# Attention kernel: the row maxima are split into two parts before the TensorE transposes instead of after them

**Profiler page.** How to read it: one execution, slowest core, us unless ns; L and a number is a source line. 1 busy time by engine, 2 the same in 40 slices (tenths; PEclk the granted TensorE clock), 3 DMA queues, 4 the chain that set the end, 5 groups by cost and what they waited for, 6 DMA issues and landing times.

```text
span 246.4 us, 5822 instructions
## 1 busy us (share of the span) xinstructions
PE 226.8 (92%) x2321; PEld 150.1 (61%) x2321; DVE 169.5 (69%) x271; ACT 137.7 (56%) x268; POOL 108.8 (44%) x90
## 2 busy tenths in 40 slices
PE   6899988899979989999999999999999899899982
PEld 2388855565657654755775657558765565575552
DVE  7578879922898975657997649759965695941224
ACT  2513624367814363688625886694068447758940
POOL 6635998916621430043182160572580025199000
PEclk9999999999995997999999999999999999999997
DMA  6994400553052000002566100025036000001102
GB/s 196 358 352 147 122 0 14 190 196 124 0 187 72 8 0 3 5 3 82 170 203 207 37 0 5 3 71 187 6 121 221 4 8 3 1 8 43 45 3 85
DMA packets 15791, 21.49 MB, mean 87 GB/s; under 512 B 2068, under 2 KB 9236, under 8 KB 15764
## 3 DMA queue, kind: packets, MB, share of 16 engines
q1 hardware_dynamic: 14704, 19.54, 23.9%
q10 hardware_dynamic: 868, 1.05, 1.3%
q0 software_dynamic: 192, 0.52, 1.0%
HBM read 6.16 MB, written 2.10 MB: 34 GB/s over the span
## 4 chain that ended last, share of the span: by engine, by line
PE 70%; DVE 20%; issue 5%; ACT 2%; POOL 1%; DVEq 0%; ACTq 0%; POOLq 0%
PE o_ps L463 15%; PE ring_ps L574 10%; DVE rowmax L766 9%; PE ring_ps L546 9%; PE ring_ps L529 9%; PE ring_ps L510 8%; PE ring_ps L481 5%; PE ring_ps L473 5%; PE ring_ps L520 3%; PE ring_ps L614 3%; DVE rowmax L770 1%; PE ring_ps L560 1%; DVE stack_q L411 1%; PE ring_ps L619 1%; PE ring_ps L503 1%
## 5 line engine op out<-in xcount | busy, mean ns | idle before, releaser
L878 ACT ACTIVATE probs<-ring_ps 128x512 f32<-128x512 f32 x160 | 84.1, 616 | 24.2 <-PE ring_ps L481 18.4
L766 DVE TENSOR_REDUCE rowmax<-ring_ps 128x2 f32<-128x1024 f32 (+3 forms) x79 | 79.8, 1040 | 23.9 <-PE ring_ps L481 23.0
L546 PE MATMUL ring_ps<-stack_k,stack_q 62*128 62x512 f32 (+3 forms) x320 | 49.5, 381 | 6.2 <-DVE rowmax L766 4.4
L481 PE MATMUL ring_ps<-ident_bf,masks 64*128 64x64 bf16 (+1 forms) x704 | 47.0, 211 | 0.0
L574 PE MATMUL ring_ps<-stack_q,stack_k 64*128 64x128 f32 (+3 forms) x256 | 38.8, 366 | 2.7 <-DVE rowmax L766 1.5
L463 PE MATMUL o_ps<-probs,vaug 128*17 128x256 f32 (+3 forms) x496 | 36.8, 437 | 0.4 <-ACT probs L878 0.4
L546 PEld LDWEIGHTS ring_ps<-stack_k,stack_q 62*128 62x128 f32 x320 | 26.8, 194 | 15.8 <-issue 9.0
L481 PEld LDWEIGHTS ring_ps<-ident_bf,masks 64*128 64x128 bf16 x704 | 21.5, 97 | 16.9 <-issue 9.4
L574 PEld LDWEIGHTS ring_ps<-stack_q,stack_k 64*128 64x128 f32 x256 | 21.0, 188 | 10.7 <-issue 8.4
L510 PE MATMUL ring_ps<-xnT,wqk_sb 128*128 128x512 f32 x96 | 24.8, 403 | 2.1 <-DVE wqk_sb L722 1.1
L463 PEld LDWEIGHTS o_ps<-probs,vaug 128*17 128x17 f32 x496 | 12.9, 98 | 21.8 <-issue 16.4
(11 more groups left out here) (91 smaller groups left out, 275.2 us busy)
## 6 DMA issues: line engine op xcount, KB each, us to landing
stack_q<-parts SPq DMA_DIRECT2D x48, 128.0 KB, 2.6
stack_k<-parts SPq DMA_DIRECT2D x42, 128.0 KB, 2.6
probs<-factors SPq DMA_DIRECT2D x2, 1024.0 KB, 9.2
out<-result SPq DMA_DIRECT2D x8, 256.0 KB, 2.5
xbuf<-x SPq DMA_DIRECT2D x3, 512.0 KB, 8.3
xbuf<-x SPq DMA_DIRECT2D x2, 256.0 KB, 3.0
probs<-wqk ACTq DMA_DIRECT2D x2, 256.0 KB, 4.9
stack_k<-parts POOLq DMA_DIRECT2D x4, 128.0 KB, 3.9
```

The lines of the kernel that those rows point to most:

```text
L481: return pe.matmul(diagonal[:, :, half * ROWS:(half + 1) * ROWS], masks[rows, of_maxima, half, :], own, start=False, stop=(half == 1))
L546: pe.matmul(ps[:, s * width:(s + 1) * width], qk[b % 2][0][rows, h // SIDES, tile * P:(tile + 1) * P], qk[b % 2][1][rows, h // SIDES, 0:wi ...
L766: dve.tensor_reduce(of_both, keys, AX_X, ALU.max).then_inc(taken[kind], 2)
L878: act.activation(probs[:, chunk % PROB_SLOTS, :], ps[:, :], ACT.Exp, scale=float(HD) ** -0.5).then_inc(taken[kind], 1)
```

**Timings so far.**

- time, median of 2 runs: 250.65 us (248.72 to 252.58)
- time of the profiled execution: 248.21 us
- its span: 246.4 us
- granted TensorE clock, mean: 0.974
- TensorE (PE) busy: 226.8 us, 92%
- VectorE (DVE) busy: 169.5 us, 69%
- ScalarE (ACT) busy: 137.7 us, 56%
- chain that ended last: PE 70%, DVE 20%, issue 5%, ACT 2%

**Computes.**

```python
x = L0_attn_x
xn = _layernorm(x, axis=-1)
# attention of xn
qkv = xn @ Wqkv.T + bqkv
q, k = _rope(q), _rope(k)                       # rotary, per head
att = jnp.einsum('bhqd,bhkd->bhqk', q, k) * scale
att = jnp.where(causal, att, -jnp.inf)
att = jax.nn.softmax(att, axis=-1)
s = (att @ v) @ Wo.T + bo
# gate
g = _silu(jnp.einsum('btd,rde->bte', xn, factors) / math.sqrt(rank) + bias)  # summed over r
x = x + s * g
```

**Modification.** VectorE makes both parts from `rowmax` while queries are still on the partitions, with two instructions over 32 (or 16) elements a partition, into a new tile `max_parts`. TensorE transposes both parts at once into 16 (or 8) rows, one ScalarE copy takes them out, and the two DMAs follow. The VectorE instruction on 512 elements a partition that made the low part out of PSUM is gone. TensorE no longer waits on the count of the reductions but on `s_max_parts`, which VectorE raises when it gets to the step. The list of steps is as before.

```diff
-        shift = sb("shift", [UH, SHIFT_ROWS, T], F32R)
+        max_parts = sb("max_parts", [P, QT, SHIFT_ROWS * UH], F32R)
+        shift = sb("shift", [SHIFT_ROWS * UH, T], F32R)
...
+        def parts_of_max(kind, b, i):
+
+            return 1 if kind == "first_shift" else 1 + count("shift", b, i)
...
                 elif kind in ("first_shift", "shift"):
                     pairs = shift_pairs(kind, b, i)
-                    pe.wait_ge(taken["maxima"], count("maxima", b, (i * UG + pairs.stop // 2) * MAX_CHUNKS - 1))
+                    rows = SHIFT_ROWS * SIDES * (pairs.stop - pairs.start)
+                    pe.wait_ge(s_max_parts, parts_of_max(kind, b, i))
                     for t in range(QT):
-                        mm = pe.transpose(ps[0:SIDES * (pairs.stop - pairs.start), t * P:(t + 1) * P],
-                                          rowmax[:, t, i, SIDES * pairs.start:SIDES * pairs.stop], ident[:])
+                        mm = pe.transpose(ps[0:rows, t * P:(t + 1) * P], max_parts[:, t, 0:rows].bitcast(F32), ident[:])
                     mm.then_inc(done_pe[kind], 1)
...
                     dve.wait_ge(done_pe[kind], count(kind, b, i + 1))
-                    if b > 0 and i % (UG * MAX_CHUNKS) == 0:
-                        unit = i // (UG * MAX_CHUNKS)
-                        dve.wait_ge(done_pe["shift"], count("shift", b - 1, unit))
...
                 elif kind in ("first_shift", "shift"):
                     pairs = shift_pairs(kind, b, i)
-                    rows = slice(0, SIDES * (pairs.stop - pairs.start))
-                    dve.wait_ge(s_shift_high, count(kind, b, i) + (kind == "shift"))
-                    dve.scalar_tensor_tensor(out=shift[rows, 1, :], in0=ps[rows, :], scalar=-1.0,
-                                             in1=shift[rows, 0, :].bitcast(F32), op0=ALU.mult, op1=ALU.subtract
-                                             ).then_inc(taken[kind], 1)
+                    n = SIDES * (pairs.stop - pairs.start)
+                    dve.wait_ge(taken["maxima"], count("maxima", b, (i * UG + pairs.stop // 2) * MAX_CHUNKS - 1))
+                    made = parts_of_max(kind, b, i)
+                    if made > 1:
+                        dve.wait_ge(done_pe["first_shift"], 1)
+                    if made > 2:
+                        dve.wait_ge(done_pe["shift"], made - 2)
+                    found = rowmax[:, :, i, SIDES * pairs.start:SIDES * pairs.stop]
+                    dve.tensor_scalar(max_parts[:, :, 0:n], found, -1.0, None, ALU.mult).then_inc(s_max_high, 1)
+                    dve.wait_ge(s_max_high, made)
+                    dve.scalar_tensor_tensor(out=max_parts[:, :, n:2 * n], in0=found, scalar=-1.0,
+                                             in1=max_parts[:, :, 0:n].bitcast(F32), op0=ALU.mult, op1=ALU.subtract
+                                             ).then_inc(s_max_parts, 1)
...
-                    rows = slice(0, SIDES * (pairs.stop - pairs.start))
-                    act.activation(shift[rows, 0, :], ps[rows, :], ACT.Copy, scale=-1.0).then_inc(s_shift_high, 1)
+                    heads = SIDES * (pairs.stop - pairs.start)
+                    rows = slice(0, SHIFT_ROWS * heads)
+                    act.activation(shift[rows, :], ps[rows, :], ACT.Copy).then_inc(taken[kind], 1)
                     act.wait_ge(taken[kind], n)
                     stacked = s_first_shift if kind == "first_shift" else s_shift[b % PARITIES][i]
                     for r in range(SHIFT_ROWS):
                         act.dma_start(qk[b % PARITIES][0][shift_row(r), i * UP + pairs.start:i * UP + pairs.stop, :]
-                                      .bitcast(F32), shift[rows, r, :].bitcast(F32)).then_inc(stacked, 16)
+                                      .bitcast(F32), shift[r * heads:(r + 1) * heads, :].bitcast(F32)
+                                      ).then_inc(stacked, 16)
```

More of the change, by code:

```diff
@@ L340, in block_kernel @@
         s_first_shift = sem("first_shift_stacked")
-        s_shift_high = sem("shift_high_ready")
+        s_max_high = sem("maxima_high_ready")
+        s_max_parts = sem("maxima_parts_ready")
         s_shift = [[sem(f"shift_stacked{i}_{u}") for u in range(UNITS)] for i in range(PARITIES)]
```

**Effect.** The edit cost 8.6% of the run time.

The changed kernel took 270.44 us (median of 11 runs), the kernel before 248.8 us beside it (10 runs): a ratio of 1.086 (95% interval 1.081 to 1.091), some 21 us slower. Now and then an execution of a kernel is over 1.5% above its fastest one, at a lower granted clock; ratios leave these out, medians do not. The forecast direction was right, its 256.0 us and its range up to 260.0 us were far too low.

The account below looks back on a forecast made before the run. TensorE bounds the kernel (92% busy); delays 2.1 + 2.4 + 4 x 1.0 + 3 x 0.2 = 9.1 us, less about 2.5, add 6 us to about 250: 256.0 us, 8 times in 10 between 251.5 and 260.0.

Parts of the forecast that it names:

- VectorE's backlog: At the transposes: they used to overtake VectorE's queued work, now TensorE waits for it; 9.1 us of delay over nine groups.
- the reduction of the next batch near 125 us: Transposes that ran at 125.13 wait for VectorE's reduction ending at 126.71 and the pair, starting 2.1 us later.
- the rotary products near 174 us: Transposes that ran at 174.31 wait for VectorE, held by the rotary products until 176.29: 2.4 us later.
- the four places counted at 1 us each: Transposes near 43, 77, 149 and 198 us: timeline shows 1.2 to 2 us, partly taken up, so 1 us each.
- shorter VectorE work, earlier banks and slack in later ring waits: Across the kernel: these take about 2.5 us off the 9.1 us of delay, leaving 6 us more.
- The place counted as in time: Last group of transposes, one of three taken as served in time or nearly, at 0.2 us each.
- The price of a lone small instruction: VectorE's added pairs: from a small row of 0.25 us for 16 elements a partition, 0.5 us a pair.
- the removed VectorE instructions: Nine of 0.68 us; VectorE saves under 0.2 us a time, bank and DMA issue come 0.7 us sooner, little on chain.

**Why the prediction had the direction right and the size wrong.**

**The main cause of the measured outcome** is that TensorE's transposes now wait until VectorE comes to the step in its own list, where before they needed only reductions that were often long finished. TensorE stood still 17.6 us for it, in eight of nine places; the span grew by 19.3 us. Putting that wait alone into the kernel before made it 5.3% slower, some 13 us. In the changed kernel, splitting directly behind the last reduction cut the wait from 17.6 to 6.4 us and the loss from 8.6% to 2.8% (255.09 us).

**Where the change acts, and which way.** The prediction said that TensorE bounds the kernel and would wait for VectorE's backlog, at the reduction of the next batch near 125 us and at the rotary products near 174 us. Both waits are there, 2.30 us (2.1 forecast) and 3.37 us (2.4 forecast). This step held. The forecast added 6 us to a base of about 250 us; the base was 248.8 us when measured ten times, so 6 us stand against 21.6 us.

**The step that failed: the four places counted at 1 us each.** Near 43, 77, 149 and 198 us the prediction read 1.2 to 2 us and cut it to 1, since the chain ran through VectorE close by. The waits were 2.79, 3.12, 1.42 and 2.03 us, 9.4 us instead of 4; at the first of them 1.0 us is the hold by GpSimd that the next paragraph describes. It then took off another 2.5 us for shorter VectorE work, earlier banks and slack in later ring waits. Nothing of that size showed: TensorE's waits for banks in the first pass were 4.4 us before and 4.1 us after, and the transposes of the last group came 19.29 us later, as much as the whole span grew. The delay fell clearly only once, from 5.70 to 3.92 us between 77 and 99 us, where the kernel before itself ran at a granted clock of 0.50 for 10 us. That the chain runs through VectorE near a wait does not mean that the wait is made up there: while TensorE stands, it produces nothing for VectorE to reduce, and VectorE's idle time before its reductions of the scores, which mostly waits for TensorE, grew from 23.9 to 31.7 us.

**The place counted as in time.** The last group was given 0.2 us and cost 2.00 us. VectorE did come in time, but its first small instruction took 1.99 us instead of 0.18, until a GpSimd instruction ended. The price of a lone small instruction was safe (0.5 us estimated for a pair, 0.37 us measured), but the prediction never asked what ran on GpSimd beside it. Six of the eighteen were stretched, by 4.4 us in all; with reductions in their place, which took 0.19 us at the same point, the loss went from 8.6% to 6.9%.

**The clock was not in the sum.** The forecast has no term for it. The granted clock was 0.50 for at least 3.3 us behind the waits near 43, 77, 125, 174 and 198 us. Behind the last three the delay grew by 4.3 us more than the waits themselves (15.4 against 11.1 us from the fourth group to the last), and the kernel before kept 1.00 there. Before the fourth group it goes the other way, as the kernel before had its own 10 us at 0.50: waits of 6.5 us left a delay of 3.9 us. So 17.6 us of waits, 4.3 us more and 2.6 us less make the 19.3 us. That the lower clock is all of the 4.3 us is read from where it falls and not shown by a run of its own. With matmuls that nobody reads keeping TensorE busy in the waits, the mean clock was 0.995 instead of 0.967 and the loss 5.3% instead of 8.6% (261.02 us), so low clock costs the changed kernel about 8 us; how much the kernel before would gain in the same way was not measured.

**What the change was worth in itself.** The prediction gave little to the removed VectorE instructions (0.68 us each). With the pair moved up and reductions of the same size in its place the kernel took 249.31 us, 1.006 of the time before (1.001 to 1.010), so the split ahead of the transposes brings nothing that can be measured. Of the nine removed instructions the chain of the kernel before held a whole one only near 199 us (0.67 us).

**The causes account for the outcome**: in points of the ratio, moving the pair up takes off 5.9, reductions for the pair 1.8, both together 8.0 of the 8.6. Each of these figures includes what the clock gives back with the shorter waits, which was not separated.

**What to carry to other kernels.**

When work is moved from behind a step of the bounding engine to ahead of it, look at where the helping engine stands in its list at that moment, not at the length of the work: two instructions of 0.18 and 0.19 us, placed ahead of TensorE, cost some 21 us here. Two thirds of it came back by issuing them where their input was ready, and nearly all when they also no longer waited for GpSimd. Count each such wait of a bounding engine in full, unless a later wait of that same engine shows room for it. Before putting a short VectorE instruction with SBUF operands in front of that engine, see whether a long GpSimd instruction runs at that moment.

**What the runs showed of the hardware that was not expected.**

A VectorE TENSOR_SCALAR or SCALAR_TENSOR_TENSOR of 32 elements a partition from SBUF to SBUF took 0.17 to 0.19 us alone and up to 1.99 us beside a GpSimd instruction, and ended within 0.06 us of its end (235.38 and 235.34 us, 186.73 and 186.67 us, 45.65 and 45.63 us). A TENSOR_REDUCE of the same size, also SBUF to SBUF, never took more than 0.19 us, with the same GpSimd instruction running. The Trainium skill, SBUF — State Buffer, section "Who interferes with whom", states that VectorE and GpSimd share a pair of SBUF ports as an exclusive lock, that a tensor_scalar in a two-port mode, or an instruction with two SBUF inputs beside a GpSimd instruction that reads SBUF, waits for it until the other has finished, and that a tensor_reduce on trn2 does not. The traces of this case agree, with 1.99 us against 0.19 us; in which mode the TENSOR_SCALAR ran they do not show.

TensorE's clock fell behind a wait in which it had stood still for 3.3 us: 0.50 granted, the level of 1.2 GHz, and 6 matmuls of 512 columns that take 1.6 us at full clock took 2.86 us behind the wait of 2.30 us. It fell behind the wait of 2.03 us as well, and in the kernel before at 73 us, where TensorE had been busy for 1.77 of the 3 us before. Filling the waits with matmuls that nobody reads brought a mean of 0.995 and a kernel about 8 us faster.
